# A language-model block on one core: a new order of each head group's work on all five engines

## The chip, the cores and the metric

The kernel runs on one core of a Trainium2 chip. The metric is the device time of one execution, in microseconds (us), lower is better. Engine names in the profile: PE is TensorE, PEld its weight loads, DVE VectorE, ACT ScalarE, POOL GpSimd, SP SyncE (it only issues DMAs here).

## The reference, cut to what matters

```
h = take(emb_weight, x) + 2 * (take(lora_A, x) @ lora_B.T)      # x: 8 batches of 512 tokens, D = 256
h = h + attention(layernorm(h))    # 16 query heads, 8 key/value heads of 128, RMS norm of q and k,
                                   # rotary embedding, causal softmax, output projection wo
h = h + experts(layernorm(h))      # 8 experts of 256x256, top 2 by a router, softmax of the two logits
```

All values are float32.

## The kernel before, in words

**Tiling.** A batch is four tiles of 128 tokens. The work goes in 64 **groups** `n` = 8 batches `b` times 8 key/value heads `g`. A group handles two query heads: eight **units** `u` (head r = u // 4, query tile t = u % 4). For a unit, TensorE makes the scores (`score`), VectorE the row maximum with the mask (`maximum`), ScalarE the exponential, VectorE the reciprocal of the sum (`inverse_sum`), GpSimd (units 6 and 7: ScalarE) the scaling (`normalise`), TensorE the transposes of the probabilities (`prob_transpose`, 1 to 4 blocks by t), ScalarE and VectorE copy them out of PSUM in two parts, a rounded value and its remainder (`probs_hi`, `probs_lo`), since each product is made in three passes of a rounded format (`three_pass`, lines 881 to 883). After four units follows `value_product(n, r)`, its copies `heads_hi` and `heads_lo`, and one group later `output_product` and `add_attention`.

**The pipeline.** During group n the queries, keys and values of group n + 1 are made: `project(n+1, t)`, on ScalarE `squares` (with a copy of the values to `vraw`), on VectorE `rotate`, on GpSimd `rotate_sum`, `head_rms`, `norm_heads`, then `qk_transpose`, `queries_hi` and `queries_lo`. `values_hi` and `values_lo` turn all of `vraw` into `V` once a group.

**Extra work of some groups.** g = 1 and g = 4: layer norm statistics, root and `norm_apply` (the transposes come one group later); g = 2: the gather of the next batch's embedding rows; g = 3: the next batch's LoRA transposes and products, and the router of the batch before; g = 4 to 7, from the second batch on: 4 expert tiles, `expert` on TensorE and two `add_expert` each on VectorE. The first ten groups also split the weights (`split`), one or two pieces each.

**What sets the order.** There is no scheduler: the function `group(n)` of each engine writes the order out by hand, and engines meet only at semaphores. PSUM has eight banks: `pj0`, `pj1` for projections and experts, `tp0`, `tp1` for transposes, `sc0`, `sc1` for scores, `ov` for the value product, LoRA and norm transposes, `op` for the output product and the router. A bank is claimed on TensorE (`claim_pj`, `claim_tp`, `claim_ov`) by a wait for the last reader of what lay there. `project(n, 0)` and the experts of even tiles use `pj0`, and these readers are `rotate` (and the copy to `vraw`), and `add_expert`.

## Time and profile before

| | us |
|---|---|
| median of 3 runs | 1758.67 (1752.02 to 1760.46) |
| the profiled execution | 1753.57 |
| its span, first to last instruction | 1751.8 |
| PE busy | 1593.6 (91%) |
| DVE busy | 1332.1 (76%) |
| ACT busy | 1075.8 (61%) |
| POOL busy | 909.0 (52%) |

A busy PE is not a PE at its peak. A group takes 22 to 30 us. A stretch from one `values_lo` (line 658, once a group, on VectorE) to the next is used as the group's window.

### The profile page before, as it was taken

What the parts mean: (1) busy time and instruction counts of PE and PEld (TensorE: products, weight loads), DVE (VectorE), ACT (ScalarE), POOL (GpSimd) and SP (SyncE); (2) the same over time, 40 slices, a digit from 0 to 9 for tenths busy, and PEclk for the clock granted to TensorE, in tenths of its full rate; (3) what the DMA queues carried; (4) which work ended last, traced back from release to release, by engine and by line L of the source; (5) the groups of instructions that cost most, each with busy time, mean ns of one, the idle gap of its engine ahead of it and who ended that gap; (6) DMA issues with size and microseconds to landing.
All of it is one profiled execution on the core that took longest, in us unless ns stands there. A gap on an engine that the chain in (4) does not pass through costs nothing.

```text
span 1751.8 us, 31034 instructions
## 1 busy us (share of the span) xinstructions
PE 1593.6 (91%) x9376; PEld 1336.4 (76%) x9376; DVE 1332.1 (76%) x4031; ACT 1075.8 (61%) x3970; POOL 909.0 (52%) x1253
## 2 busy tenths in 40 slices
PE   4888999899989999899998999989999899999988
PEld 2767777778877887778877788777887778878876
DVE  5778888587777787778776887768787687787766
ACT  2766777566666566666566565656667565676640
POOL 4556555453564554654565554654545553565430
PEclk9899999999999999999999999999999999999999
DMA  3132234022210221112221122111230122211111
GB/s 108 63 97 85 73 141 155 31 73 73 85 59 28 74 97 61 62 49 73 73 85 38 51 96 85 49 62 49 73 109 31 56 73 73 85 49 49 73 49 48
DMA packets 23682, 124.46 MB, mean 71 GB/s; under 512 B 3024, under 2 KB 7520, under 8 KB 10720
## 3 DMA queue, kind: packets, MB, share of 16 engines
q1 hardware_dynamic: 21984, 118.02, 19.0%
q0 software_dynamic: 1536, 4.46, 0.8%
q8 instruction: 80, 1.31, 0.3%
q14 instruction: 82, 0.67, 0.1%
HBM read 105.69 MB, written 16.78 MB: 70 GB/s over the span
## 4 chain that ended last, share of the span: by engine, by line
PE 56%; DVE 17%; POOL 14%; ACT 6%; issue 5%; DMA 0%; SPq 0%; DVEq 0%; POOLq 0%
PE pj L881 8%; PE pj L883 7%; PE pj L882 7%; PE tp L964 6%; PE tp L945 4%; PE ov L883 4%; PE ov L882 4%; POOL ropeA L366 4%; PE ov L881 3%; POOL rms L374 3%; PE sc L882 3%; PE sc L883 3%; PE sc L881 2%; POOL ropeA L383 2%; DVE ropeB L640 2%
## 5 line engine op out<-in xcount | busy, mean ns | idle before, releaser
L366 POOL TENSOR_TENSOR ropeA<-ropeA,ropeB 128x384 f32<-128x384 f32 x256 | 259.9, 1015 | 378.8 <-DVE ropeB L640 378.1
L486 ACT ACTIVATE prob<-sc,nbias 128x128 f32<-128x128 f32 (+3 forms) x512 | 272.9, 533 | 210.9 <-DVE nbias L664 205.9
L499 ACT ACTIVATE pT<-tp 128x128 fp32r<-128x128 f32 (+3 forms) x512 | 227.9, 445 | 262.4 <-PE tp L964 259.4
L676 DVE TENSOR_TENSOR pT<-tp,pT 128x128 fp32r<-128x128 f32 (+3 forms) x512 | 249.5, 487 | 149.4 <-ACT pT L499 145.9
L390 POOL TENSOR_SCALAR prob<-prob,rsum 128x128 f32<-128x128 f32 (+3 forms) x384 | 190.8, 501 | 317.4 <-DVE rsum L670 310.5
L664 DVE CUSTOM_DVE_ANT_0 sc<-sc,mask_w 128x128 f32<-128x128 f32 (+3 forms) x512 | 247.1, 500 | 70.7 <-PE sc L883 68.3
L964 PE MATMUL tp<-ident_f,prob 128*128 128x128 f32 x1280 | 235.5, 284 | 49.7 <-DVE qkT L653 23.7
L964 PEld LDWEIGHTS tp<-ident_f,prob 128*128 128x128 f32 x1280 | 149.2, 142 | 123.9 <-POOL prob L390 69.3
L881 PE MATMUL pj<-W,ln1T 128*128 128x512 f32 x512 | 219.6, 429 | 22.9 <-DVE ropeB L640 19.0
L383 POOL TENSOR_TENSOR ropeA<-ropeA,rinv 128x384 f32<-128x384 f32 x256 | 210.8, 844 | 39.4 <-DVE rinv L647 38.8
L467 ACT ACTIVATE sq_junk<-pj 128x128 f32<-128x128 f32 x768 | 201.8, 277 | 24.4 <-PE pj L883 23.0
L883 PE MATMUL pj<-W,ln1T 128*128 128x512 f32 x512 | 205.0, 400 | 0.0
L882 PE MATMUL pj<-W,ln1T 128*128 128x512 f32 x512 | 204.0, 398 | 0.0
L881 PE MATMUL sc<-qkT 128*128 128x128 f32 (+3 forms) x512 | 192.7, 376 | 0.0
L374 POOL TENSOR_TENSOR rms<-ssq,half 128x6 f32<-128x6 f32 x128 | 170.8, 1334 | 8.8 <-ACT sq_junk L467 8.7
L881 PE MATMUL ov<-pT,V 128*128 128x512 f32 (+3 forms) x512 | 164.3, 321 | 8.1 <-DVE emb L609 4.3
L653 DVE TENSOR_TENSOR qkT<-tp,qkT 128x384 fp32r<-128x384 f32 x256 | 134.6, 550 | 43.6 <-ACT qkT L476 42.8
L883 PE MATMUL sc<-qkT 128*128 128x128 f32 (+3 forms) x512 | 166.4, 325 | 0.0
L882 PE MATMUL sc<-qkT 128*128 128x128 f32 (+3 forms) x512 | 165.9, 324 | 0.0
L883 PE MATMUL ov<-pT,V 128*128 128x512 f32 (+3 forms) x512 | 165.4, 323 | 0.0
L882 PE MATMUL ov<-pT,V 128*128 128x512 f32 (+3 forms) x512 | 164.7, 322 | 0.0
L467 ACT ACTIVATION_READ_ACCUMULATOR sq_junk<-pj 128x1 f32 x768 | 159.7, 208 | 0.0
(118 smaller groups left out, 4039.0 us busy)
## 6 DMA issues: line engine op xcount, KB each, us to landing
W<-w_split SPq DMA_DIRECT2D x58, 1024.0 KB, 4.8
WE<-w_split SPq DMA_DIRECT2D x30, 1024.0 KB, 4.8
w_split<-W SPq DMA_DIRECT2D x8, 1024.0 KB, 6.5
staging<-in_w_slices SPq DMA_DIRECT2D x12, 512.0 KB, 4.1
w_split<-WE SPq DMA_DIRECT2D x4, 1024.0 KB, 5.5
out_h<-h SPq DMA_DIRECT2D x7, 512.0 KB, 3.0
staging<-in_wo SPq DMA_DIRECT2D x4, 512.0 KB, 4.3
emb<-in_table,idx_all POOLq DMA_INDIRECT x32, 3.0
```

The source lines that it names most:

```text
L366: nc.gpsimd.tensor_tensor(ropeA[:, t], ropeA[:, t], ropeB[:, t], ALU.add)\
L374: nc.gpsimd.tensor_tensor(rows(rms), rows(ssq), half[:, 0:6], ALU.pow).then_inc(s_root, 1)
L383: nc.gpsimd.tensor_tensor(ropeA[:, t], ropeA[:, t], rinv[:, t][:, :, None].to_broadcast([P, 3, HD]), ALU.mult)\
L467: nc.scalar.activation(sq_junk[:, (3 * t + c) % 4], pj[t % 2][:, c * HD:(c + 1) * HD], ACT.Square, scale=float(HD) ** -0.5, accum_out=ssq[ ...
L486: nc.scalar.activation(prob[:, u % 4, 0:w], sc[u % 2][:, 0:w], ACT.Exp, bias=nbias[:, u:u + 1], scale=-1.0, accum_out=rowsum[:, u:u + 1]). ...
L499: nc.scalar.activation(pT[:, u // NT, 0, 0:t + 1, t * P:(t + 1) * P], tp[u % 2][:, 0:t + 1, :], copy).then_inc(s_pTh, 1)
L664: nc.vector.tensor_tensor_reduce(out=sc[u % 2][:, 0:w], in0=sc[u % 2][:, 0:w], in1=mask_w[:, T - w:], scale=-1.0, scalar=3e38, op0=ALU.add ...
L676: nc.vector.tensor_tensor(pT[:, r, 1, 0:t + 1, cols], tp[u % 2][:, 0:t + 1, :], raw(pT[:, r, 0, 0:t + 1, cols]), ALU.subtract)\
L881: mm(dst, lhs[0], rhs[0], start=start, stop=False)
L882: mm(dst, lhs[0], rhs[1], start=False, stop=False)
L883: return mm(dst, lhs[1], rhs[0], start=False, stop=stop)
L964: last = nc.tensor.transpose(tp[u % 2][:, kt], prob[:, u % 4, kt * P:(kt + 1) * P], ident_f[:])
```

## The change

Per group, engine by engine, in words:

- **Values by tile.** `vraw` is gone. `values_hi(n, t)` and `values_lo(n, t)` round each 128-column tile straight from `pj`; `V` has two buffers. So the claim on `pj` waits for `values_lo` (`s_vl`) as well as for `rotate`.
- **Maximum, then rotation.** On VectorE the maximum of the unit stands ahead of `rotate`, and `values_lo` and `probs_lo` behind. Tile 0 of the projection is rotated at the end of the group before.
- **Transposes in turn.** `prob_transpose` and `qk_transpose` take the banks of `P_BANK` and `Q_BANK`, and the two query transposes of unit 6 are moved, one into the value product, one behind the output product.
- **End of the group.** `score(n+1, 0)` moves ahead of the last probability transposes, and `project(n+2, 0)` directly behind the last expert tile.
- **Layer norm.** The root is a power of -0.5, and `norm_apply` runs on GpSimd; the statistics move to unit 5.
- **LoRA.** Transposes, products and `embed` move one to two units later; the gathers move from units 0 to 3 to units 5 to 7.
- **Start and last group.** The rotary tables are written in 9 instructions instead of 36; the sums and scalings of the first group's queries run on VectorE; in the last group the expert tiles go with units 1, 2, 3 and 6.

The core of the diff (bookkeeping of names, semaphores and memory left out):

```diff
+P_BANK = [0, 1, 0, 1, 0, 0, 1, 1]
+Q_BANK = [1, 0, 0, 1]
...
         # GpSimd, group(n)
                 for u in range(U):
-                    if u in (2, 3) and norm_of(n):
-                        norm_root(norm_of(n)[0], u - 2)
+                    if u == 1 and nxt:
+                        head_rms(n + 1, 0)
+                    if u < NT:
+                        normalise(n, u + 2)
+                    if 1 <= u < NT and nxt:
+                        rotate_sum(n + 1, u)
...
+                    if u == 6 and normed:
+                        norm_root(normed[0], 0)
+                        norm_root(normed[0], 1)
+                    if u == 7 and nxt:
+                        normalise(n + 1, 0)
+                    if u == 7 and normed:
+                        norm_apply(normed[0], normed[1], 0)
...
         # VectorE
             def rotate(n, t):
-                dve.wait_ge(s_vraw, NT * n + t + 1)
+                if early(n, t):
+                    dve.wait_ge(s_sq, 12 * n + 3)
+                else:
+                    dve.wait_ge(s_vh, NT * n + t + 1)
...
+            def values_lo(n, t):
+                dve.wait_ge(s_vh, NT * n + t + 1)
+                nc.vector.tensor_tensor(V[:, n % 2, 1, t], pj[t % 2][:, 3 * HD:], raw(V[:, n % 2, 0, t]),
+                                        ALU.subtract).then_inc(s_vl, 1)
...
+                    if u in (3, 4) and b + 1 < B and g == LORA_G:
+                        embed(b + 1, u - 3)
...
         # TensorE
-                claim_pj(t % 2, ((s_rope, NT * n + t + 1), (s_vraw, NT * n + t + 1)))
+                claim_pj(t % 2, ((s_rope, NT * n + t + 1), (s_vl, NT * n + t + 1)))
...
+                    if u == 4:
+                        if b + 1 < B and g == LORA_G:
+                            lora_product(b + 1, 1)
+                        if carry:
+                            output_product(n - 1, 0)
+                        score(n, 6)
+                    if u == 5:
+                        value_product(n, 0, [0])
+                        if nxt:
+                            qk_transpose(n + 1, 0)
+                        value_product(n, 0, [1, 2, 3])
+                    if u == 6 and carry:
+                        output_product(n - 1, 1, [0])
+                    if u == 7 and nxt:
+                        score(n + 1, 0)
+                    prob_transpose(n, u)
...
+                    if expert_tile(n, u):
+                        expert(*expert_tile(n, u))
+                if n + 2 < GROUPS:
+                    project(n + 2, 0)
                 if nxt:
-                    for t in range(2):
-                        score(n + 1, t)
...
+                    score(n + 1, 1)
+                    qk_transpose(n + 1, 2)
+                value_product(n, 1, [0])
+                if nxt:
+                    qk_transpose(n + 1, 3)
+                value_product(n, 1, [1, 2, 3])
```

**TensorE, end of a group with experts** (`pj1<-WE` is the last expert tile, `sc0` and `sc1` the next group's first scores, `tp1<-ident_f,ropeA` and `tp0<-ident_f,ropeA` query and key transposes, `pj0<-W` the projection of two groups on). Before:

```order
L964 MATMUL tp1<-ident_f,prob 128x128 x4
L881 MATMUL pj1<-WE,ln2T 128x512
...
L881 MATMUL sc0<-qkT 128x128
...
L881 MATMUL sc1<-qkT 128x256
...
L945 MATMUL tp0<-ident_f,ropeA 128x128 x3
L881 MATMUL pj0<-W,ln1T 128x512
```

Now:

```order
L932 MATMUL sc0<-qkT 128x128
...
L1015 MATMUL tp1<-ident_f,prob 128x128 x4
L932 MATMUL pj1<-WE,ln2T 128x512
...
L932 MATMUL pj0<-W,ln1T 128x512
...
L932 MATMUL sc1<-qkT 128x256
...
L996 MATMUL tp0<-ident_f,ropeA 128x128 x3
```

The projection into `pj0` has moved ahead of a score and a transpose; the other score has moved out from between it and the expert tile.

**VectorE, the same place** (`h<-pj` are the expert sums, `yT` is `heads_lo`, `pT` is `probs_lo`, `sc0,nbias` a maximum). Before:

```order
L676 TENSOR_TENSOR pT<-tp0,pT 128x3x128
L750 SCALAR_TENSOR_TENSOR h<-pj1,wfull,h 128x256 x2
L676 TENSOR_TENSOR pT<-tp1,pT 128x4x128
L750 SCALAR_TENSOR_TENSOR h<-pj0,wfull,h 128x256 x2
L682 TENSOR_TENSOR yT<-ov,yT 128x512
L664 ISA sc0,nbias<-sc0,mask_w 128x128
```

Now:

```order
L710 TENSOR_TENSOR pT<-tp1,pT 128x3x128
L686 TENSOR_TENSOR qkT<-tp0,qkT 128x3x128
L784 SCALAR_TENSOR_TENSOR h<-pj1,wfull,h 128x256 x2
L698 ISA sc0,nbias<-sc0,mask_w 128x128
L698 ISA nbias 128x1
L716 TENSOR_TENSOR yT<-ov,yT 128x512
L710 TENSOR_TENSOR pT<-tp1,pT 128x4x128
L784 SCALAR_TENSOR_TENSOR h<-pj0,wfull,h 128x256 x2
```

Between the sums of tile 1 (`pj1`) and tile 2 (`pj0`) there now stand a maximum and `heads_lo` too.

**VectorE in a group with g = 3** (`emb<-ov,emb` is `embed`). Before, from unit 2:

```order
L609 SCALAR_TENSOR_TENSOR emb<-ov,emb 128x2x256
L664 ISA sc0,nbias<-sc0,mask_w 128x128
L664 ISA nbias 128x1
L676 TENSOR_TENSOR pT<-tp0,pT 128x3x128
L638 TENSOR_TENSOR ropeA<-pj0,tabA 128x384
```

Now, from unit 3:

```order
L698 ISA sc1,nbias<-sc1,mask_w 128x256
L698 ISA nbias 128x1
L671 TENSOR_TENSOR ropeA<-pj1,tabA 128x384
L673 TENSOR_TENSOR ropeB<-pj1,tabB 128x384
L704 RECIPROCAL rsum<-rowsum 128x1
L691 TENSOR_TENSOR V<-pj1,V 128x128
L710 TENSOR_TENSOR pT<-tp1,pT 128x4x128
L648 SCALAR_TENSOR_TENSOR emb<-ov,emb 128x2x256
L698 ISA sc0,nbias<-sc0,mask_w 128x384
```

The first `embed` has moved from the head of a unit to behind all of unit 3's work.

## Rows read from the trace of the kernel before

**Rows 1.** The page, engines: busy us (share of the span), instructions

```profile
PE 1593.6 (91%) x9376; PEld 1336.4 (76%) x9376; DVE 1332.1 (76%) x4031; ACT 1075.8 (61%) x3970; POOL 909.0 (52%) x1253
```

**Rows 2.** Windows: length, busy PE, PEld, DVE, ACT, POOL, granted clock, DMA share, GB/s

```profile
671.73:693.72 21.99, 20.73 (x130) 17.59 (x129) 17.06 (x53) 15.95 (x63) 13.09 (x18) 1.00 0.19 66
693.72:718.15 24.43, 21.55 (x128) 17.46 (x127) 20.19 (x66) 16.12 (x63) 14.89 (x22) 1.00 0.12 44
718.15:743.18 25.03, 21.03 (x131) 17.46 (x129) 18.28 (x55) 17.17 (x65) 17.58 (x22) 1.00 0.20 65
743.18:771.84 28.66, 27.32 (x172) 23.38 (x173) 19.44 (x73) 16.95 (x65) 13.09 (x18) 1.00 0.10 37
771.84:800.79 28.95, 26.55 (x154) 21.99 (x153) 23.98 (x78) 16.39 (x63) 15.14 (x22) 1.00 0.21 74
827.89:854.56 26.67, 25.85 (x154) 22.06 (x153) 20.60 (x61) 16.29 (x63) 13.10 (x18) 1.00 0.23 80
532.13:562.37 30.24, 28.89 (x172) 24.65 (x173) 19.53 (x73) 17.10 (x65) 13.06 (x18) 0.94 0.10 36
539.00:542.00 3.00, 3.00 (x10) 2.27 (x10) 2.28 (x8) 1.17 (x3) 0.57 (x1) 0.62 0.00 0
```

**Rows 3.** Waits of PE, whole trace: us in total, times, longest us

```profile
PE tp L964 <- DVE qkT L653: 23.7, 37, 1.1
PE tp L964 <- POOL prob L390: 21.1, 34, 2.2
PE pj L881 <- DVE ropeB L640: 19.0, 48, 0.5
PE pj L881 <- DVE h L750: 16.3, 28, 1.2
PE ov L904 <- DVE yT L682: 10.5, 7, 1.5
...
PE tp L945 <- POOL ropeA L383: 9.5, 21, 1.3
```

**Rows 4.** Timeline, units 0 and 1 of a plain group: start, duration, instruction, wait before

```profile
673.87 0.50 PE L881 MATMUL pj<-W,ln1T 128*128 128x512 f32 x1 [0.45 <-DVE ropeB L640]
674.00 0.68 DVE L664 CUSTOM_DVE_ANT_0 sc<-sc,mask_w 128x512 f32<-128x512 f32 x1
...
674.62 0.56 DVE L638 TENSOR_TENSOR ropeA<-pj,tabA 128x384 f32<-128x384 f32 x1
...
675.56 0.42 DVE L676 TENSOR_TENSOR pT<-tp,pT 128x256 fp32r<-128x256 f32 x1
```

**Rows 5.** Timeline, end of a group with experts (the group of 618 to 645)

```profile
637.52 0.50 PE L881 MATMUL pj<-WE,ln2T 128*128 128x512 f32 x1 [0.37 <-DVE h L750]
...
637.81 0.69 DVE L676 TENSOR_TENSOR pT<-tp,pT 128x512 fp32r<-128x512 f32 x1 [0.35 <-ACT pT L499]
...
638.42 1.09 DVE L750 SCALAR_TENSOR_TENSOR h<-pj,wfull,h 128x256 f32<-128x256 f32 x2
...
639.02 0.22 PE L881 MATMUL sc<-qkT 128*128 128x128 f32 x1
...
639.43 0.68 DVE L682 TENSOR_TENSOR yT<-ov,yT 128x512 fp32r<-128x512 f32 x1
```

**Rows 6.** Waits of PE in the g = 3 window 743.18 to 771.84

```profile
PE ov L881 <- DVE emb L609: 0.7, 1, 0.7
```

**Rows 7.** Groups by line: count, busy us, mean ns, idle before and its releaser

```profile
L609 DVE SCALAR_TENSOR_TENSOR emb<-ov,emb 128x512 f32<-128x512 f32 x16 | 10.9, 678 | 1.2 <-PE ov L911 1.2
L614 DVE BATCH_NORM_STATS2 stats<-emb 128x6 f32<-128x256 f32 x32 | 11.8, 411 | 0.1
L658 DVE TENSOR_TENSOR V<-vraw,V 128x512 fp32r<-128x512 f32 x64 | 44.3, 692 | 0.0
L390 POOL TENSOR_SCALAR prob<-prob,rsum 128x256 f32<-128x256 f32 x128 | 62.5, 489 | 3.5 <-DVE rsum L670 2.0
```

**Rows 8.** Timeline of PE in the last group

```profile
1683.95 0.55 PE L964 MATMUL tp<-ident_f,prob 128*128 128x128 f32 x3 [2.20 <-POOL prob L390]
```

More of the change, by code:

```diff
@@ L247, in h_of, with early @@
             return h[:, b % 2, t0:t1]
+        def early(n, t):
+            return t == 0 and n > 0
         def norm_of(n):
@@ L761, in group, with add_experts @@
                 turned = norm_of(n - 1)
+                def add_experts(u):
+                    if expert_tile(n, u):
+                        for i in range(EPC):
+                            add_expert(*expert_tile(n, u), i)
                 for u in range(U):
+                    if u in (2, 4) and turned:
+                        normed_lo(turned[0], turned[2], u // 2 - 1)
+                    if u == 5 and nxt:
+                        queries_lo(n + 1, 0)
+                    if u == 5:
+                        inverse_sum(n, 7)
+                    if u == 7 and nxt:
+                        maximum(n + 1, 0)
+                    if u == 7:
+                        heads_lo(n, 0)
+                    for v in ahead(u):
+                        maximum(n, v)
+                    if u == 2 and nxt:
+                        norm_factors(n + 1, 0)
+                    if 1 <= u < NT and nxt:
+                        rotate(n + 1, u)
+                    if u in (1, 2, 3):
+                        inverse_sum(n, u + 2)
+                    if u < NT and nxt:
+                        values_lo(n + 1, u)
+                    probs_lo(n, u)
+                    if u == 0:
+                        if carry:
+                            heads_lo(n - 1, 1)
+                        inverse_sum(n, 2)
+                    if u == 4:
+                        inverse_sum(n, 6)
+                    if u in (3, 4) and b + 1 < B and g == LORA_G:
+                        embed(b + 1, u - 3)
+                    if u == 4 and carry:
+                        add_attention(n - 1, 0)
+                    if u == 5 and nxt:
+                        norm_factors(n + 1, 1)
+                    if u == 5 and pieces:
+                        split(pieces[0])
+                    if u == 5 and normed:
+                        norm_stats(normed[0], normed[1], 0)
+                        norm_stats(normed[0], normed[1], 1)
+                    if u == 6 and nxt:
+                        queries_lo(n + 1, 1)
@@ L774, in group @@
-                    for v in ahead(u):
-                        maximum(n, v)
-                    if u < 2 and nxt:
-                        rotate(n + 1, u)
-                    if u == 6 and nxt:
-                        norm_factors(n + 1, 1)
-                    if u == 6 and nxt:
-                        queries_lo(n + 1, 0)
-                        queries_lo(n + 1, 1)
-                    if u != 5:
-                        probs_lo(n, u)
-                    if u == 7 and len(pieces) > 1:
-                        split(pieces[1])
@@ L799, in group @@
-                    if chunk is not None and u >= 5:
-                        add_expert(b - 1, chunk, u - 5, 0)
-                        add_expert(b - 1, chunk, u - 5, 1)
-                heads_lo(n, 0)
+                    add_experts(u - 1)
+                    if u == 7 and nxt:
+                        inverse_sum(n + 1, 0)
                 if nxt:
-                    maximum(n + 1, 0)
                     maximum(n + 1, 1)
+                if n + 2 < GROUPS:
+                    rotate(n + 2, 0)
@@ L816, in group @@
-                if chunk is not None:
-                    add_expert(b - 1, chunk, 3, 1)
-                heads_lo(n, 1)
-                if nxt:
-                    values_lo(n + 1)
+                add_experts(U - 1)
+                if len(pieces) > 1:
+                    split(pieces[1])
             split(0)
@@ L844, in _ @@
             inverse_sum(0, 1)
+            rotate(1, 0)
             split(2)
@@ L850, in _, with add_last @@
             rows = h[:, (B - 1) % 2]
+            def add_last(t):
+                for i in range(EPC):
+                    add_expert(B - 2, NCH - 1, t, i)
+            heads_lo(n, 1)
+            add_last(0)
             for pair in range(2):
@@ L854, in _ @@
                 norm_stats(e, rows, pair)
[L855 to L861 removed]
+            for t in range(1, NT):
+                add_last(t)
             for pair in range(2):
@@ L1066, in group @@
-                    prob_transpose(n, u)
-                    if u <= 4:
-                        score(n, ahead(u)[-1])
-                    if chunk is not None and u >= 4:
-                        expert(b - 1, chunk, u - 4)
-                if nxt:
-                    for t in range(2):
-                        score(n + 1, t)
-                    for t in range(2, NT):
-                        qk_transpose(n + 1, t)
-                        if t == 2 and n + 2 < GROUPS:
-                            project(n + 2, 0)
```

298 lines of the change are left out of this document (137 added, 161 removed).

## The prediction

> **What bounds the kernel now.** I read the page first. TensorE is busy 91% of the span, VectorE 76%, GpSimd 52% [rows 1], so the end is set by TensorE's own work and by what it waits for. The windows come next: one batch, group by group [rows 2]. The groups are not alike. A plain one (g = 0, first row) takes 21.99 us with 20.73 busy on TensorE; g = 1 takes 24.43 and g = 2 takes 25.03 with hardly more TensorE work, so their surplus is waits; g = 3 with router and LoRA takes 28.66; a group with expert tiles takes 26.67 with 25.85 busy, near its floor. VectorE has 17 us of work in a plain group and 20.6 in one with experts, so it is second everywhere, and GpSimd has 13 to 17.6. The gain can come from TensorE's waits alone, and those are in the third view [rows 3]: the six rows add up to 23.7 + 21.1 + 19.0 + 16.3 + 10.5 + 9.5 = 100.1 us in 175 waits. After a wait the first pass lasts 0.50 us [rows 4, 5] since its weight load is not hidden; I take 0.17 for that restart each time (an estimate), 30 us. What a reordering can win is thus about 130 us, 7%. What it gives back is whatever new waits it makes.
>
> **Part 1, the waits that go.** *Unit 6.* Before, both query transposes stand ahead of the transposes of unit 6, which wait for `queries_lo` of tile 0, 37 times, 0.64 each [rows 3]. Now they lie apart, between other products. Gone. *GpSimd.* The waits for `normalise` and for `norm_heads` (34 and 21) belong to groups with a layer norm root or with the gathers; both move to units 5 to 7, where GpSimd has slack (13 of 22 us busy in a plain group [rows 2]). `norm_apply` comes to it: four instructions like the 128x256 one of 489 ns, about 2.0 us, bounded by the 438 to 692 ns of like sizes [rows 7], at the group's end. g = 1 would have 14.9 + 2 = 17 us of 23. Gone. *LoRA transposes.* At the head of g = 3 they wait 1.5 us for `heads_lo` of the group before, 7 times [rows 3]. Now they stand behind unit 1. Gone. *`rotate`.* 48 waits of 0.4 for tile 0's rotation [rows 4]: it now runs a group earlier. Gone, but see below. *`add_expert`.* 28 waits, 16.3 us; the last expert tile waits for the sums of tile 1 [rows 5]. This place is only changed, so I take it out here and price it anew. All told: minus 130.
>
> **Part 2, the waits that come,** each from the new order and the pitch of the rows.
>
> *Projection of tile 3.* It takes bank `pj1`, which now frees only after maximum, rotation, reciprocal and `values_lo` of unit 1, since the maximum stands first. VectorE, from the end of the 512-wide scores: 0.2 to see them, 0.62 (674.00 to 674.62), 0.94 for a rotation (674.62 to 675.56) [rows 4], 0.1, and `values_lo` 0.2 to 0.3 (a quarter of the columns of the 692 ns row [rows 7], whose fixed part stays; bound from above 0.42, the 256-column remainder [rows 4]). That is 2.1 us; TensorE has 1.4 + 0.3 + 0.4 of work meanwhile, less 0.2 of overlap. Wait 0.25, restart 0.17, in some 48 groups: plus 20. Bounds 5 and 35.
>
> *Transposes of unit 7.* They take `tp1` from unit 6, so its two copies must be done; about 0.35 in the 35 groups without experts: plus 12. The statistics now stand ahead of `probs_lo` of unit 6: 4 x 0.41 [rows 7] and four small ones, 2.2 us, of which 0.9 is slack. 1.3 in the 8 groups without experts that have them and 0.35 in 6 with: plus 12. Bounds of both together 10 and 35.
>
> *End of a group with experts (28 groups).* This is the largest new term. `project(n+2, 0)` stands directly behind the last expert tile and wants `pj0`, which the sums of tile 2 free. Count from the start of tile 2 on TensorE: its passes 1.5 (637.52 to 639.02 [rows 5]), a small score 0.3, four transposes 0.4, tile 3 1.5, so TensorE arrives at 3.7. VectorE starts the remainder of query tile 1 at 0.8 (transposes, then ScalarE's copy), and then 0.5 (half a rotation), sums of tile 1 1.0 (638.42 to 639.43), the 128-column maximum 0.2, `heads_lo` 0.6 of its 0.68, `probs_lo` 0.6 (637.81 to 638.42), sums of tile 2 1.1 [rows 5]: 4.8, a bit over 4.85 with the signal. Before, `heads_lo` and the maximum came behind those sums and two scores and a transpose ahead of the projection, so nothing waited here. Lost: 1.15, and two restarts as the wait falls in two pieces (tile 3 waits for tile 1's sums too), 1.45. Times 28: plus 41. Bounds 12 (no more than now) and 70.
>
> *g = 3 (7 groups).* `lora_product(b+1, 1)` wants `ov` from the first `embed`, which now stands behind all of unit 3 on VectorE, while TensorE has just issued unit 3's scores: 0.2, maximum of 256 columns 0.4, rotation 0.94, 0.1, 0.2, `probs_lo` of four blocks 0.6, `embed` 0.68 [rows 4, 5, 7] = 3.1 us with TensorE idle. Then `value_product` wants `ov` from the second `embed`: 0.2 + 0.6 + 0.2 + 0.1 + 0.68 = 1.8, against 0.7 now [rows 6]. With restarts 5.2 x 7: plus 37. Bounds 20 and 45.
>
> **Part 3, what lies elsewhere.** The copies of values: 64 `V` remainders of 692 ns [rows 7] become 256 of about 0.25, plus 20 us of VectorE time, against some 30 us of `norm_apply` and reciprocals that leave it; ScalarE loses 64 wide copies. None of these engines bounds, and what they add to chains is in the terms above; cover gone, the 20 us would count. The last group waits 2.20 for `normalise` [rows 8], since nothing of a next group fills it; expert tiles now stand there: minus 3. The tables and the first group's sums on VectorE: minus 3 (0 to 6, an estimate; nothing waits behind GpSimd there any more). SyncE's loads are as large as before and go ahead of need: nothing, bounds 0 and plus 3. The two `V` buffers take a wait away that the trace does not show: nothing.
>
> **The sum.** -130 + 20 + 12 + 12 + 41 + 37 - 3 - 3 = -14. I add -2 for the small row of `embed` waits that goes (0.7 in 7 groups [rows 6], part of it counted). The profiled execution took 1753.57 us: 1737.6. The median of the three shown is 5 us above it, so a median may lie 0 to 5 above my sum; I say 1738.
>
> **A rule of the Trainium skill against this change.** In the trace TensorE's granted clock is full nearly everywhere. It fell once in a while: in 539 to 542 it was 0.62 of full, so the lower level of 1.2 GHz for much of it, right behind the router's and LoRA's small products, and that g = 3 group took 30.24 us against 28.66 in one where it stayed at 1.00 [rows 2]. So a fall costs 1.6 us. "TensorE: Matmul & The Clock Gate", section "What's actually happening", says that the default is the throttled rate and that activity releases it. By that rule idle stretches inside g = 3 would bring the fall back each time. The rows neither bear it out nor refute it, as no long idle stretch lies in a g = 3 group now; it is rival 2.
>
> **The rivals.**
>
> *1. VectorE keeps ahead.* It loses `norm_apply` and may reach unit 6 early enough that tile 2's sums end before tile 3. Then the expert term is 12 instead of 41 and the unit 7 terms fall by 8: -16 - 29 - 8 = -53, 1700. For it: VectorE has 6 us free in a group with experts [rows 2]. Against it: its start there hangs on a transpose that TensorE itself makes late.
>
> *2. The clock falls in g = 3.* Two idle stretches in each of 7 groups: 1.6 to 3.2 each [rows 2], 11 to 22, so 1749 to 1760. For it: the fall was seen in this place. Against: 28.66 without it.
>
> *3. VectorE paces the groups with experts (slower than before).* After them it still has two query remainders, `add_attention` and tile 3's sums, so it starts the next group about 2 us late, and `normalise` of unit 3 stands behind `head_rms` on GpSimd. If the chain from tile 2's start to its sums is not 4.85 but over 5.4, the term is above 2.0 a group and the sum above zero; at 6.2 it is 2.9 x 28 = 81 instead of 41, and the time 1778. Against it: 20.6 of 26.67 us busy [rows 2].
>
> *4. The order changes nothing.* The banks alternated before too, and what VectorE gains in one unit it waits in the next: 1750 to 1760.
>
> **How the numbers follow.** Forecast 0.45 (1712 to 1752 by its bounds, taken together), rival 1 0.25, rival 2 0.14, rival 3 0.10, rival 4 0.06. The range of 8 in 10 reaches from rival 1 to short of rival 3: 1698 to 1768. About 0.5% (9 us) is what a measurement can tell from no change. Faster by more: most of the forecast and all of rival 1, 0.64. Within: the forecast's upper end, rival 4 and most of rival 2, 0.22. Slower: 0.14.
>
> **What would show it.** A plain window near 21.2, g = 1 near 22.9, g = 2 near 21, without waits of `prob_transpose` for GpSimd; g = 3 near 32 with a wait of about 3 at the second LoRA product; groups with experts at 27.2 to 27.5 with about 1 us at `project` for `add_expert`. I am wrong if g = 3 stays below 29, if the wait for `add_expert` is under 0.5, or if `prob_transpose` still waits for GpSimd in g = 1 and 2.

## The result, and the profile after

The changed kernel takes 1732.77 us (median of 4 runs, 1728.11 to 1738.56) against 1758.95 (1752.02 to 1760.46); the ratio is 0.986, 95% interval 0.9814 to 0.9907. The forecast was 1738. The profiled execution took 1728.11 us, its span is 1726.3. That is 25.5 less span than before. The total is close to the forecast, but it hides errors of both signs, as the windows show.

The page, engines, and under its chain of waits the shares by engine, after and (last line) before:

```profile
PE 1565.6 (91%) x9376; PEld 1352.6 (78%) x9376; DVE 1322.8 (77%) x4108; ACT 1037.0 (60%) x3906; POOL 979.8 (57%) x1310
...
PE 60%; DVE 25%; ACT 6%; issue 5%; POOL 4%; DMA 0%; DVEq 0%; SPq 0%; POOLq 0%
...
PE 56%; DVE 17%; POOL 14%; ACT 6%; issue 5%; DMA 0%; SPq 0%; DVEq 0%; POOLq 0%
```

TensorE is still 91% busy. In the chain that ended last GpSimd fell from 14% to 4% and VectorE rose from 17% to 25%: what TensorE waits for has moved to one engine. TensorE's idle time as a whole did not shrink. Span less busy is 158.2 us before (1751.8 - 1593.6 [rows 1]) and 160.7 now (1726.3 - 1565.6), while its busy time fell by 28.0 with the same 9376 matmuls. By name, the largest waits of TensorE over the whole trace are these (us in total, times, longest); they answer to [rows 3]:

```profile
PE pj L932 <- DVE h L784: 55.1, 59, 1.4
PE ov L962 <- DVE emb L648: 21.6, 8, 2.9
PE tp L1015 <- DVE pT L710: 21.4, 16, 2.9
PE ov L932 <- DVE emb L648: 12.2, 7, 1.7
```

Of the six rows of [rows 3] the waits of `prob_transpose` and of the key transposes for GpSimd (21.1 and 9.5) are gone, and so are those for the query remainders in unit 6, for the rotation and for the LoRA transposes. The wait of the projections' banks for the expert sums has grown from 16.3 us in 28 times to 55.1 in 59. New are those of the transposes of unit 7 (21.4), and the two waits for `embed`, 33.8 together, were small before:

```profile
PE ov L881 <- DVE emb L609: 4.3, 6, 0.7
...
PE ov L911 <- DVE emb L609: 2.9, 1, 2.9
```

The windows of one batch, each from unit 0's first probability transpose to that of the next group (length, busy PE, PEld, DVE, ACT, POOL, granted clock, DMA share, GB/s), answer to [rows 2]; they are g = 0, 1, 2, 3, 4, 5 and 7, and last a g = 3 group of the next batch:

```profile
654.86:676.18 21.32, 20.07 (x130) 17.75 (x130) 17.91 (x57) 15.52 (x60) 13.06 (x19) 1.00 0.22 75
676.18:697.09 20.91, 19.88 (x131) 17.81 (x130) 18.68 (x63) 15.60 (x60) 16.95 (x24) 1.00 0.14 52
697.09:717.92 20.83, 20.76 (x139) 18.40 (x139) 18.27 (x57) 16.58 (x62) 18.78 (x25) 1.00 0.20 65
717.92:749.58 31.66, 27.00 (x166) 23.54 (x166) 19.52 (x73) 16.30 (x62) 14.17 (x20) 0.95 0.13 43
749.58:777.84 28.26, 26.03 (x155) 22.22 (x155) 24.23 (x76) 15.69 (x60) 17.32 (x25) 1.00 0.20 75
777.84:806.56 28.72, 26.76 (x163) 22.91 (x163) 21.41 (x65) 16.69 (x62) 15.47 (x21) 1.00 0.21 75
834.72:862.89 28.17, 26.04 (x155) 22.15 (x154) 20.47 (x63) 15.74 (x60) 13.06 (x19) 1.00 0.21 76
...
925.94:960.69 34.75, 30.09 (x167) 25.72 (x166) 19.53 (x73) 16.30 (x62) 14.17 (x20) 0.85 0.12 39
```

These windows start elsewhere in a group than those of [rows 2], and for g = 3 that matters: the group of 28.66 there lasts 26.56 when it is cut as here. So g = 3, 26.5 to 29.7 in the six middle batches before, is now 31.7 to 34.8 with no work added. g = 1 and 2 have become the shortest groups, and the groups with experts are 1.5 us longer than 26.67, which they were by either cut. With the same start of a group in both traces, the six middle batches sum up like this (mean length in us; the difference is that over all six, worked out from the starts of the groups in the two timelines):

| g | 0 | 1 | 2 | 3 | 4 | 5 | 6 | 7 | sum |
|---|---|---|---|---|---|---|---|---|---|
| before | 22.13 | 24.93 | 26.85 | 27.85 | 28.90 | 27.12 | 26.69 | 26.67 | |
| after | 21.30 | 21.69 | 20.79 | 33.17 | 28.25 | 28.77 | 28.17 | 28.17 | |
| difference | -4.9 | -19.4 | -36.4 | +31.9 | -3.9 | +9.9 | +8.8 | +9.0 | -5.0 |

So the middle of the program, 1267 us long, gained 5. The other 20 of the 25.5 us lie outside it: 4.5 by the start of the second group, 5.7 in the rest of the first batch, and 10 in the last batch and the tail. The reordering wins 64.6 us in four of the eight groups and loses 59.6 in the other four. The 21.69 of g = 1 is a mean of five groups of 20.9 and one of 25.63, in batch 1, the last group that splits weights, where the clock was 0.87.

Where the groups with experts lose it, in the timeline of the changed kernel (start, duration, instruction, wait before): the boundary at 834.72, where `project(n+1, 1)` stands early in the next group, and the end of that next group, with `project(n+2, 0)`:

```profile
834.90 0.68 DVE L729 TENSOR_TENSOR h<-op,h 128x512 f32<-128x512 f32 x1
...
835.49 1.09 DVE L784 SCALAR_TENSOR_TENSOR h<-pj,wfull,h 128x256 f32<-128x256 f32 x2
...
836.64 0.50 PE L932 MATMUL pj<-W,ln1T 128*128 128x512 f32 x1 [1.09 <-DVE h L784]
...
857.30 1.09 DVE L784 SCALAR_TENSOR_TENSOR h<-pj,wfull,h 128x256 f32<-128x256 f32 x2
...
858.54 0.47 PE L932 MATMUL pj<-W,ln1T 128*128 128x512 f32 x1 [0.83 <-DVE h L784]
```

At 858.54 `project(n+2, 0)` waits 0.83 for the sums of tile 2, as forecast. At 836.64 `project(n+1, 1)` waits 1.09 for the sums of tile 3, which are the last work of VectorE's group, behind `add_attention` (834.90). That second wait is in no term of the prediction. By place, the 55.1 us of waits for expert sums are about 29 in 26 groups at `project(n+1, 1)`, 24 in 26 groups at `project(n+2, 0)`, and 2.5 elsewhere.

### The profile page after: what moved, and what is told of

Read it like the earlier page. It is cut to its first block, busy times and chain, and to the rows that moved or that the text cites. A ratio compares the mean times of both kernels' runs of the same rounds, so it can differ in the third digit from the quotient of the medians.

```text
span 1726.3 us, 31352 instructions
## 1 busy us (share of the span) xinstructions
PE 1565.6 (91%) x9376; PEld 1352.6 (78%) x9376; DVE 1322.8 (77%) x4108; ACT 1037.0 (60%) x3906; POOL 979.8 (57%) x1310
## 4 chain that ended last, share of the span: by engine, by line
PE 60%; DVE 25%; ACT 6%; issue 5%; POOL 4%; DMA 0%; DVEq 0%; SPq 0%; POOLq 0%
PE pj L932 8%; PE pj L934 7%; PE pj L933 7%; PE tp L1015 6%; DVE h L784 4%; PE sc L934 3%; PE sc L932 3%; PE sc L933 3%; PE op L932 3%; DVE pT L710 3%; PE op L934 3%; PE op L933 3%; PE ov L934 3%; PE ov L933 3%; PE tp L996 3%
## 5 line engine op out<-in xcount | busy, mean ns | idle before, releaser
L698 DVE CUSTOM_DVE_ANT_0 sc<-sc,mask_w 128x128 f32<-128x128 f32 (+3 forms) x512 | 252.1, 496 | 199.9 <-PE sc L934 197.9
L384 POOL TENSOR_TENSOR ropeA<-ropeA,ropeB 128x384 f32<-128x384 f32 x252 | 255.9, 1015 | 2.6 <-DVE ropeB L673 2.6
L1015 PE MATMUL tp<-ident_f,prob 128*128 128x128 f32 x1280 | 230.6, 278 | 22.2 <-DVE pT L710 21.4
L1015 PEld LDWEIGHTS tp<-ident_f,prob 128*128 128x128 f32 x1280 | 156.3, 142 | 52.8 <-issue 23.8
L686 DVE TENSOR_TENSOR qkT<-tp,qkT 128x384 fp32r<-128x384 f32 x256 | 140.5, 552 | 72.9 <-ACT qkT L501 72.4
L932 PE MATMUL ov<-pT,V 128*128 128x512 f32 (+3 forms) x512 | 175.5, 343 | 14.1 <-DVE emb L648 12.2
L392 POOL TENSOR_TENSOR rms<-ssq,half 128x6 f32<-128x6 f32 x128 | 171.0, 1336 | 20.9 <-ACT sq_junk L495 20.0
L932 PEld LDWEIGHTS pj<-W,ln1T 128*128 128x128 f32 x512 | 98.1, 192 | 102.6 <-issue 49.9
L934 PE MATMUL ov<-pT,V 128*128 128x512 f32 (+3 forms) x512 | 166.0, 324 | 0.0
L933 PE MATMUL ov<-pT,V 128*128 128x512 f32 (+3 forms) x512 | 165.3, 323 | 0.0
```

The source lines that it names most:

```text
L384: nc.gpsimd.tensor_tensor(ropeA[:, t], ropeA[:, t], ropeB[:, t], ALU.add)\
L698: nc.vector.tensor_tensor_reduce(out=sc[u % 2][:, 0:w], in0=sc[u % 2][:, 0:w], in1=mask_w[:, T - w:], scale=-1.0, scalar=3e38, op0=ALU.add ...
L932: mm(dst, lhs[0], rhs[0], start=start, stop=False)
L933: mm(dst, lhs[0], rhs[1], start=False, stop=False)
L934: return mm(dst, lhs[1], rhs[0], start=False, stop=stop)
L1015: last = nc.tensor.transpose(tp[P_BANK[u]][:, kt], prob[:, u % 4, kt * P:(kt + 1) * P], ident_f[:])
```

## The experiments

Each run is the changed kernel with one edit, unless said otherwise; "before" is the kernel before on the same chip.

**The embeds ahead.** VectorE, `group(n)`: the two `embed` calls at the head of units 3 and 4, where the kernel before had them at a unit's head.

```diff
                 for u in range(U):
...
+                    if u in (3, 4) and b + 1 < B and g == LORA_G:
+                        embed(b + 1, u - 3)
                     for v in ahead(u):
...
-                    if u in (3, 4) and b + 1 < B and g == LORA_G:
-                        embed(b + 1, u - 3)
```

> The changed kernel with one move on VectorE: both `embed` of a g = 3 group stand at the head of units 3 and 4, ahead of the maxima, no longer behind the unit's work. Theory: the 3 us and 1.7 us that TensorE idles in each of 7 groups are the place of `embed` alone, so these groups fall from 31.7 (34.7 where the granted clock fell) to about 27, and the falls of the clock in them go with the idle stretches: 35 to 45 us less, about 1690. Rival: other VectorE work of units 3 and 4 bounds these groups anyway, and the clock falls behind the router's small products as it did in the kernel before: under 20 us less, and windows with a clock under 1.00 stay.

Measured: 1675.69 us (1671.22 to 1679.86), ratio to before 0.9552 (0.9522 to 0.9581), so 57 less than the changed kernel. Two g = 3 windows of this run:

```profile
695.41:720.60 25.19, 25.19 (x166) 22.15 (x166) 19.54 (x73) 16.14 (x62) 14.20 (x20) 1.00 0.16 54
896.83:922.05 25.22, 25.22 (x167) 22.17 (x167) 19.54 (x73) 16.15 (x62) 14.22 (x20) 1.00 0.16 54
```

TensorE is busy for the whole of the group and the clock stays at 1.00. Both waits for `embed` are gone and nothing came in their place. The group fell by 6.5 from 31.66 and by 9.5 from 34.75. Of this the waits are 2.9 + 1.7, the restarts 0.3; the other 1.6 and 4.6 are the clock's, which is why the gain is larger than expected. Of the choices of the change that the runs took back one by one this was the dearest: VectorE's place of two instructions of 0.68 us.

**The sums of tile 3 ahead.** VectorE, end of `group(n)`: the last expert sums directly behind unit 7.

```diff
+                add_experts(U - 1)
                 if nxt:
                     maximum(n + 1, 1)
...
                     add_attention(n - 1, 1)
-                add_experts(U - 1)
```

> The changed kernel with the expert sums of tile 3 on VectorE moved from the end of the group to directly behind unit 7, ahead of `maximum(n+1, 1)`. Theory: the 1.09 us that the next group's projection of tile 1 waits for them go: 25 to 30 us less. Rival: VectorE then is late with the rotation and the query remainders, and the waits turn up at the value product or at the next group's transposes: within 8 us of the changed kernel.

Measured: 1698.56 us (1696.24 to 1702.41), ratio 0.9677 (0.9647 to 0.9708), 34 less, a little over the theory. A plain group behind one with experts, a group with experts, and TensorE's only wait in the latter:

```profile
851.20:871.15 19.95, 19.81 (x131) 17.81 (x130) 17.09 (x55) 15.52 (x60) 13.09 (x19) 1.00 0.18 64
1003.22:1029.99 26.77, 25.75 (x154) 22.22 (x154) 20.55 (x63) 15.74 (x60) 13.10 (x19) 1.00 0.23 80
```

```profile
PE pj L932 <- DVE h L784: 0.8, 1, 0.8
```

28.17 fell to 26.8 in g = 6 and 7, 28.72 to 27.35 in g = 5 and 21.32 to 19.95 in g = 0, which are the groups behind one with experts; g = 4 stayed. That is 1.37 each: the wait of 1.09, the one of 0.16 for `values_lo` that went with it, and a restart. The 0.8 for tile 2 is still there, and with it these groups are level with the 26.67 of [rows 2].

**`project(n+2, 0)` back.** TensorE, end of `group(n)`: it goes behind `score(n+1, 1)` and the transpose, as the order was before.

```diff
-                if n + 2 < GROUPS:
-                    project(n + 2, 0)
                 if nxt:
                     score(n + 1, 1)
                     qk_transpose(n + 1, 2)
+                if n + 2 < GROUPS:
+                    project(n + 2, 0)
```

> The changed kernel with `project(n+2, 0)` on TensorE moved back behind `score(n+1, 1)` and the transposes of query tile 2. Theory: the 0.83 us at that projection in each of 28 groups with experts is the place alone; a score and a transpose (0.7 us) now cover most of it: 15 to 25 us less. Rival: VectorE paces these groups, so what is covered here comes back at the next wait for its expert sums, the projection of tile 1 in the next group (1.09 us now): 0 to 5 us less, and that wait grows to 1.7 or more.

Measured: 1772.71 us (1769.62 to 1780.07), ratio 1.0101 (1.0062 to 1.0141): 40 more than the changed kernel, where both expectations said less. TensorE's waits in the whole trace:

```profile
PE pj L932 <- DVE h L784: 38.9, 59, 1.5
PE tp L1015 <- DVE qkT L686: 24.0, 63, 0.4
...
PE sc L932 <- DVE qkT L686: 6.8, 21, 0.3
```

The wait for the sums shrank by 16.2 as I had thought, but the groups with experts stayed at 28.16. Nearly every group got a wait of 0.4 for `queries_lo` ahead of its first probability transpose (63 times), and 21 groups without experts another of 0.3 ahead of a score. I read it so: VectorE starts the rotation of tile 0 when the projection is through, and the last query remainders stand behind it, so a later projection only moves the wait. Plain groups went from 21.32 to 22.55, and all g = 3 groups of the middle batches but one to 36.07, with the clock at 0.86 in them, where the changed kernel has 0.95 in three and 0.85 in three; part of the 40 us is thus the clock's. My theory (a wait on the way is worth its length when other work of TensorE covers it) fell: where VectorE's own order is what TensorE runs into, covering one wait brings another. The rival had the mechanism and not the price. In this order of VectorE the change was right to put the projection first.

**The gathers back.** GpSimd, `group(n)`: the gathers at units 0 to 3.

```diff
-                rows_of = {5: (0, 1), 6: (2,), 7: (3,)} if g == FETCH_G and b + 1 < B else {}
+                rows_of = {0: (0,), 1: (1,), 2: (2,), 3: (3,)} if g == FETCH_G and b + 1 < B else {}
```

> The changed kernel with the four gathers of a g = 2 group back at units 0 to 3 on GpSimd. Theory: they hold up `normalise` there as they did in the kernel before, so the seven g = 2 groups grow from 20.8 us by 2 to 2.5 and the waits of `prob_transpose` for GpSimd come back: 14 to 18 us more. Rival: with the roots gone from these units GpSimd has room for the gathers: under 4 us more.

Measured: 1763.11 us (10 runs, 1756.68 to 1771.31), ratio 1.0053 (1.003 to 1.0075), 30 more, nearly twice what the theory had. The g = 2 window, and the waits in it:

```profile
928.91:955.20 26.29, 22.58 (x138) 19.66 (x138) 18.26 (x57) 16.86 (x62) 20.26 (x26) 0.94 0.19 62
```

```profile
PE tp L1015 <- POOL prob L408: 1.9, 2, 1.4
PE tp L1015 <- DVE pT L710: 1.8, 1, 1.8
```

The group is 5.5 longer than 20.83 and near the 26.85 of before. 3.7 of this are waits, and the clock fell to 0.94, which in [rows 2] went with 1.6 us; in one batch it didn't, and there the group lasts 24.74. Over the six middle batches g = 2 lasts 25.99 on average, so the move of the gathers holds 31 of the 36.4 us that g = 2 gained (table), as Part 1 had it under "GpSimd"; some 8 of them are the clock's, which the expectation left out.

**Statistics and roots back.** VectorE's statistics at units 0 and 1, GpSimd's roots at units 2 and 3; `norm_apply` stays.

```diff
# GpSimd
+                    if u in (2, 3) and normed:
+                        norm_root(normed[0], u - 2)
...
-                    if u == 6 and normed:
-                        norm_root(normed[0], 0)
-                        norm_root(normed[0], 1)
# VectorE
-                    if u == 5 and normed:
-                        norm_stats(normed[0], normed[1], 0)
-                        norm_stats(normed[0], normed[1], 1)
+                    if u in (0, 1) and normed:
+                        norm_stats(normed[0], normed[1], u)
```

> The changed kernel with the layer norm statistics back at units 0 and 1 on VectorE and the roots back at units 2 and 3 on GpSimd (`norm_apply` stays on GpSimd at the end). Theory: the roots stand ahead of `normalise` again, so g = 1 grows from 20.9 us by about 2 and waits of `prob_transpose` for GpSimd appear in it; g = 4 hides it behind its expert waits: 12 to 25 us more. Rival: with the gathers and `rotate_sum` of tile 0 gone from there, GpSimd has room: within 6 us.

Measured: 1736.68 us (1728.01 to 1739.43), ratio 0.9892 (0.9872 to 0.9911), the same as the changed kernel. g = 1 is 20.64 (20.91), g = 4 is 29.05 (28.26). The rival held: the place of the roots and statistics together is worth nothing clear of noise. It takes 0.6 from the wait of unit 7's transposes in g = 1 (0.9 to 0.3) and adds 1.0 to the wait of `score(n, 7)` in g = 4 (0.67 to 1.65). I had put the waits of g = 1 down to the roots; with the roots where they were, those waits don't come back, so it is another part of the new order on GpSimd and VectorE that frees g = 1. Which one, no run tells.

**`norm_apply` back.** All of it on VectorE, at its group's end.

```diff
# GpSimd
-                    if u == 7 and normed:
-                        norm_apply(normed[0], normed[1], 0)
...
-                if normed:
-                    norm_apply(normed[0], normed[1], 1)
# VectorE
                 add_experts(U - 1)
+                if normed:
+                    norm_apply(normed[0], normed[1], 0)
+                    norm_apply(normed[0], normed[1], 1)
```

> norm_apply alone goes back to VectorE (four instructions at VectorE's group end, behind tile 3's expert sums), everything else as in the changed kernel. In the trace of the changed kernel each instruction takes 1.22 us on GpSimd (in the kernel before 0.41 on VectorE), 4.9 us a group in 15 groups. Theory 1, VectorE paces the groups with experts: g = 4 gets 4 x 0.41 = 1.6 us longer (28.3 to near 29.9), g = 1 less, some 0 to 1, as VectorE is 18.7 of 20.9 us busy there; together plus 10 to 20 us, 1743 to 1753. Theory 2, GpSimd's 4.9 us at the end of a group hold up the next group's normalise: taking them away gains 0 to 10 us and g = 2 and g = 5 get shorter.

Measured: 1739.05 us (1735.39 to 1745.39), ratio 0.9903 (0.9867 to 0.994), 6 more than the changed kernel; the two spreads overlap. The trace shows it better: g = 4 and g = 1 are unchanged, and the groups behind them are longer, 21.70 against 20.83 and 29.17 against 28.72. There a `norm_transpose` waits 1.0 and 0.3 for `heads_lo`, which VectorE reaches late. Over a batch 1.3 us, 9 in seven batches: theory 1 had the wrong place and was a little high, and theory 2 fell. The groups by line say what the move costs on GpSimd (count, busy us, mean ns); this is the changed kernel:

```profile
L379 POOL TENSOR_SCALAR xn<-emb,mv,rstd 128x256 f32<-128x256 f32 x32 | 39.1, 1226 | 0.2
L379 POOL TENSOR_SCALAR xn<-h,mv,rstd 128x256 f32<-128x256 f32 x32 | 38.8, 1222 | 0.2
```

**Rotation ahead of the maximum.** VectorE, units 1 to 3: rotation and `values_lo` stand ahead of the maxima, the rest of the new order kept. This is not the order of the kernel before. There, too, the maximum stands first ([rows 4]: maximum at 674.00, rotation at 674.62); what the change moved is the rotation of units 2 and 3, from behind `probs_lo` to ahead of it, and no run takes that back.

```diff
+                    if 1 <= u < NT and nxt:
+                        rotate(n + 1, u)
+                    if u < NT and nxt:
+                        values_lo(n + 1, u)
                     for v in ahead(u):
                         maximum(n, v)
...
-                    if 1 <= u < NT and nxt:
-                        rotate(n + 1, u)
...
-                    if u < NT and nxt:
-                        values_lo(n + 1, u)
```

> The changed kernel with the rotation and `values_lo` of units 1 to 3 ahead of the maximum on VectorE. Theory: the projection of tile 3 no longer waits (0.15 us now), but the exponentials of units 3 to 5 start 1.2 us later, and GpSimd's `normalise` of unit 3 and the waits of the transposes behind it take about 0.5 us in each of 60 groups: 15 to 40 us more. Rival: that chain has over 1.2 us of slack in every group, and the order of the two does not matter: within 6 us.

Measured: 1930.14 us (1928.54 to 1930.82), ratio 1.0985 (1.0964 to 1.1007): 197 more, far over its theory. The largest waits:

```profile
PE sc L932 <- ACT prob L516: 124.8, 56, 2.8
...
PE tp L1015 <- POOL prob L408: 26.5, 51, 0.7
```

`score(n, 7)` wants the bank of the scores of unit 5, which comes free with `exponential(5)`, and that waits for a maximum that now stands behind the rotation and the remainder of tile 3. It waits 2.2 us on average, in 56 groups. So the new order needs the maximum first; the 197 us are no part of what the change gained.

**The old banks.** The two tables of PSUM banks for the transposes as they were.

```diff
-P_BANK = [0, 1, 0, 1, 0, 0, 1, 1]
-Q_BANK = [1, 0, 0, 1]
+P_BANK = [0, 1, 0, 1, 0, 1, 0, 1]
+Q_BANK = [0, 1, 0, 1]
```

> The changed kernel with the old bank numbers (P_BANK 0, 1, 0, 1, 0, 1, 0, 1 and Q_BANK 0, 1, 0, 1) in the new order of the transposes. Theory: the new numbers only keep neighbours on different banks; with the old ones query tile 0 meets unit 4's bank, unit 5 meets none, and query tiles 2 and 3 and units 6 and 7 follow a neighbour in the same bank two or three times a group, each a wait for two copies of about 1 us: 60 to 150 us more. Rival: other products lie between, so it costs under 20.

Measured: 1787.88 us (1784.94 to 1791.44), ratio 1.0172 (1.015 to 1.0193), 55 more, a little under the forecast. The new waits:

```profile
PE tp L1015 <- DVE qkT L686: 49.4, 37, 3.4
...
PE tp L996 <- DVE pT L710: 14.2, 38, 0.7
```

With the old numbers query transpose 0 follows unit 4's products in one bank, and unit 7's products follow query transpose 1 in the other, so each waits for the remainder on VectorE before it, about 0.4 and 1.0 in these groups. The new order only pays with the new table: with the old one it is slower than the kernel before.

**Both moves together:** the embeds and the sums of tile 3 ahead, edits as above.

> The changed kernel with both moves on VectorE at once: `embed` at the head of units 3 and 4, and the expert sums of tile 3 directly behind unit 7. Theory: the two terms lie in different groups and add up: 57 less and 34 less than the changed kernel's 1732.8, so about 1642. Rival: they share VectorE slack (group g = 4 follows g = 3 and starts late): over 1652.

Measured: 1649.48 us (1646.09 to 1652.7), ratio 0.9388 (0.9368 to 0.9407), 83 less than the changed kernel and 6% below the kernel before; the two gains add up (57 + 34 = 91) but for 8 us. Here is where these are, a g = 3 group with no idle time:

```profile
883.31:914.75 31.44, 31.44 (x166) 26.77 (x166) 19.41 (x73) 16.39 (x62) 14.20 (x20) 0.78 0.13 43
```

```profile
886.00:889.00 3.00, 3.00 (x28) 2.75 (x27) 2.29 (x7) 2.13 (x9) 2.71 (x5) 1.00 0.00 0
889.00:894.00 5.00, 5.00 (x20) 4.09 (x20) 1.32 (x7) 1.89 (x10) 1.00 (x2) 0.62 0.00 0
894.00:899.00 5.00, 5.00 (x16) 3.51 (x14) 1.40 (x5) 1.46 (x8) 2.91 (x4) 0.50 0.18 29
```

The first stretch holds the router's products of 8 columns. The ones behind it run at 0.62 and 0.50 (0.50 of full is the lower of the two levels, 1.2 GHz), though TensorE is never idle.

**The router in halves,** in the version with both moves and in the changed kernel.

```diff
-                    if u == 1 and b > 0 and g == ROUTE_G:
-                        router_product(b - 1)
+                    if u in (1, 2) and b > 0 and g == ROUTE_G:
+                        router_product(b - 1, range(2 * u - 2, 2 * u))
```

> The version with both moves (embed ahead in g = 3, tile 3's expert sums ahead), and in it the router's 24 narrow products (8 columns each) in two halves, 12 in unit 1 and 12 in unit 2. In the trace of the version with both moves TensorE has no idle time in g = 3, yet that group lasts 25.2, 26.8 or 31.4 us, and the granted clock of the long one is 0.62, 0.50 and 0.51 in the stretches right behind the router's products. Theory: the run of narrow products brings the fall; in halves it goes, every g = 3 group from the second batch on is near 25.2 with the clock at 1.00, and the time falls by some 5 to 12 us, to 1638 to 1645 against 1649. Rival: it is not the length of that run; the groups stay between 25.2 and 31 and the time within 4 us of 1649.

> The changed kernel with the router's products in the same two halves and nothing else changed, so the idle 2.9 us ahead of the second LoRA product stay. In the changed kernel four g = 3 groups show one fall (31.66, the clock at 0.66 right behind the idle time) and three or so show a second one right behind the router's products (34.75). Theory: only the fall behind the router goes, the one behind the idle time stays: every g = 3 group from the second batch on 31.6 to 31.7, time 1728 to 1731. Rival: the falls behind the router come as before, groups of 34.7 remain, time 1729 to 1738 as now. If the group drops to 30.1 (25.2 plus 2.9 and 1.7 of waits and two restarts), the idle time did not bring the other fall either.

Measured: 1643.0 us (1638.93 to 1643.74), ratio 0.9353 (0.9334 to 0.9372), 6 below the version with both moves (the ranges of the two do not overlap, the intervals of their ratios just do); and 1729.93 us (1721.97 to 1731.74), ratio 0.9841 (0.9813 to 0.9868), no different from the changed kernel. One long and one short g = 3 group of the first, with two stretches of the long one:

```profile
686.77:716.56 29.79, 29.79 (x166) 25.81 (x166) 19.63 (x73) 16.27 (x62) 14.22 (x20) 0.83 0.14 45
694.27:696.77 2.50, 2.50 (x15) 1.95 (x15) 2.44 (x7) 0.60 (x3) 1.40 (x3) 1.00 0.01 3
696.77:706.77 10.00, 10.00 (x35) 8.21 (x34) 3.44 (x10) 3.05 (x13) 4.45 (x6) 0.51 0.30 107
887.29:912.43 25.14, 25.14 (x167) 22.14 (x167) 19.63 (x73) 16.14 (x62) 14.23 (x20) 1.00 0.16 54
```

The time is what the theory said and the groups are not: six of them last 25.16, 26.68, 29.79, 25.14, 26.72 and 26.70. Behind the router the fall comes later, after the second half, and it is absent in two of the six groups, against one in the version with both moves. In the changed kernel with halves the six are 31.65, 34.59, 34.65, 33.4, 34.63 and 34.8, so the rival held there: in five of the six the clock still falls behind the router too. The length of the run of narrow products alone is not the cause.

No run takes back the values by tile, the LoRA order apart from `embed`, or the new start and last group.

## Why the prediction was right, and where its steps were wrong

**Part 1, the waits that go (-130).** All but one row of [rows 3] went, as said. The price of `norm_apply` was wrong: 489 ns each from a row of the same shape on GpSimd [rows 7], which has one operand that differs by partition where this has two; it takes 1.22 us, so 4.9 us a group and not 2.0. Its bounds did not hold it either: the row of 692 ns is VectorE's, and 438, which [rows 7] does not show, is what `norm_apply` took on VectorE. In the middle of the program that cost no time, since GpSimd has 16.95 of 20.91 us busy in g = 1; at the start two `norm_transpose` wait 5.2 us for it. The roots' share of the gain was wrong too (the run with statistics and roots back); the gathers' was right.

**Part 2, projection of tile 3 (+20) and unit 7 with the statistics (+24).** Oversized together: 44 against some 31. `project` waits for `values_lo` 4.4 us in 13 places, where I had 48:

```profile
PE pj L932 <- DVE V L691: 4.4, 13, 1.0
```

The transposes of unit 7 wait 21.4 us in 16 places, where I had a small wait in each of 35 groups. Six of the 16 are g = 1 groups, 0.9 each, where I had 1.3 for the statistics. The other ten, 1.2 to 2.9 each and 16 us together, are the first ten groups, which also split weights on VectorE ahead of `probs_lo` of unit 6; that is in no term. With restarts of 0.17 the two rows come to 6.6 and 24.1. g = 1, said to be 22.9, lasts 20.91.

**Part 2, end of a group with experts (+41).** The largest error. The wait at `project(n+2, 0)` came at 0.83 (1.12 in g = 4) where the prediction's chain gave 1.15, with the place, the reason and the order of VectorE's work right. But the step stopped at the end of the group. VectorE's list goes on: two query remainders, `add_attention`, then the sums of tile 3, at 835.49. `project(n+1, 1)` of the next group wants that bank and waits 1.09. Rival 3 had the very list ("After them it still has two query remainders, `add_attention` and tile 3's sums, so it starts the next group about 2 us late") and asked only what it does to tile 2's chain. The run with these sums ahead puts it at 34 us of the time. Groups with experts last 28.17, over the 27.2 to 27.5 of the prediction. By the row of the waits the term is 55.1 + 59 x 0.17 = 65 where it was 41.

**Part 2, g = 3 (+37).** Mechanism and waits right to 0.2 us: 2.9 and 1.7 where the prediction has 3.1 and 1.8. The length "near 32" is 31.66 in three batches and 34.5 to 34.8 in three, and that it was met is luck: it started from the 28.66 of [rows 2]. With the cut used here the group without a fall of the clock is 25.2 (the run with the embeds ahead), the waits and restarts make it 30.1, and only the clock takes it to 31.66. Rival 2 came true beside the forecast: the clock fell in each of the six. In the group of 925.94 it fell twice, in that of 717.92 once (windows, columns as above):

```profile
926.00:929.00 3.00, 3.00 (x17) 2.46 (x17) 2.42 (x8) 2.42 (x12) 2.86 (x4) 1.00 0.34 93
929.00:931.50 2.50, 2.50 (x26) 2.44 (x24) 2.29 (x7) 1.76 (x6) 2.21 (x4) 1.00 0.00 0
931.50:936.70 5.20, 5.20 (x22) 4.11 (x21) 0.87 (x4) 1.55 (x10) 1.12 (x2) 0.67 0.00 0
936.70:941.00 4.30, 2.50 (x14) 1.93 (x13) 3.13 (x13) 2.23 (x12) 3.14 (x5) 1.00 0.32 90
941.00:946.00 5.00, 3.88 (x13) 3.04 (x14) 1.06 (x2) 0.00 (x0) 2.70 (x4) 0.59 0.34 139
946.00:950.00 4.00, 3.21 (x12) 2.58 (x11) 1.37 (x5) 0.95 (x3) 0.00 (x0) 0.66 0.00 0
```

```profile
728.70:733.00 4.30, 1.39 (x10) 1.15 (x9) 2.82 (x8) 2.00 (x10) 3.90 (x6) 1.00 0.68 242
733.00:738.00 5.00, 5.00 (x22) 4.19 (x21) 0.62 (x2) 0.28 (x1) 1.10 (x2) 0.66 0.01 2
```

Once behind the router's narrow products (931.50, no idle time), once behind the 2.9 us of idle time that end at 942.12. In the group of 717.92 only the second is there (733.00). The fall behind the idle stretch is in six of six such groups, and in the changed kernel also at the three other waits of 2.9 us behind the start (g = 3 and g = 4 of the first batch, g = 1 of the second); with the embeds ahead the six groups have no such stretch and, in that run, no fall. At 1.6 a fall, and 3.1 more where there were two, this adds 9.6 + 9.3 = 19 us, less some 8 that falls behind the router cost before (28.1 against 26.55 in three of the six groups, 29.7 in one). A fall behind an idle stretch is what the rule cited from the Trainium skill ("TensorE: Matmul & The Clock Gate", "What's actually happening") would give, that the throttled rate is the default and activity releases it; the trace agrees in these nine places. The length of the wait alone does not decide it: seven waits of 2.8 us in the run with the rotation ahead, one of 2.9 in the run with `project(n+2, 0)` back and two of 3.4 in the run with the old banks had no fall behind them. Nor does that section tell of a fall with TensorE at work throughout, which the window of 883.31 above shows at 0.78.

**Part 3, what lies elsewhere (-3, -3, -2).** Undersized: 4.5 at the start, 5.7 in the rest of the first batch and 10 in the last batch and the tail, 20 where Part 3 had 8. I priced the middle of the program and took the ends as small.

Put together: the expert term +24, the clock +11, the small waits -13, the ends -12, and g = 3 without the clock -2 (32.2 of waits and 2.4 of restarts for 37) make +8. These are read from the profiled executions, for which the sum gave 1737.6; 1728.11 came, 9.5 less. So some 18 us of gain are in no term, and no run places them. The two pages say where they are not: TensorE's idle time is 2.5 us longer than before, so the new waits ate up all that the old ones gave, and the whole gain is in its busy time, 28.0 less although the clock took more of it. Part 1 had 30 us of restarts for that, and the new waits were to take part of them back.

The total is right to 0.3%, single terms are off by up to 24, and they cancel: that the time came out so near is luck. What the prediction had right is which waits go, and the place and length of those it named for g = 3 and `project(n+2, 0)`. Its bounds are narrower than its terms: those of Part 2 alone add up to 75 below and 63 above the forecast, and taken as independent to some 39 and 35, where it has 26 and 14 (1712 to 1752).

## What to carry to other kernels

When work on one engine is put in a new order, follow each bank to its next user past the end of the loop body: the wait that was missed here belongs to the next iteration's first projection, and moving two instructions from the end of the group to directly behind unit 7 won 34 us. An instruction that the busiest engine is about to wait for goes ahead of those that it needs later (`embed` of 0.68 us ahead of a unit: 57 us), and if that engine is TensorE, its idle time can cost the clock behind it as well (1.6 us behind each 2.9 here). Moving the waiting instruction back instead can cost more than the wait: it was 40 us here.

## What the runs showed of the hardware

- The granted clock fell (0.59 to 0.66 over stretches of 4 and 5 us) behind 2.9 us without a matmul, in all six middle g = 3 groups of the changed kernel; the clock's part of the group was 1.6 us with this fall alone and about 4.6 with one behind the router too. Ten waits of 2.8 to 3.4 us in three other runs had no fall behind them.
- In g = 3 groups it also fell with TensorE busy 100%, each time close behind the router's products of 8 columns: 0.78 over the group of 883.31, 6.2 us longer than the 25.2 of its like. The same g = 3 code had no fall in any of six groups in one run (1669.4 us span) and falls in five of six in another. What decides that is open; halving the run of narrow products moved it and won 6 us, but didn't end it.
- `tensor_scalar` on GpSimd over 128x256 with two operands by partition took 1.22 us against 0.49 with one [rows 7], and 0.44 for the same instruction on VectorE (kernel before).
- The best version is that with both moves and the router in halves, 1643.0 us, 6.5% below the kernel before.
